# Reordering VectorE's second-product adds against the next block's norm, fold and operand-sum steps

## The edit

Four edits in DVE's order of issue; no instruction is added, dropped or resized. At p = 1 the two `fnorm` steps of the first quarter of the next block's operands go from ahead of `part(q + 1, "1")` to behind `fin(q, "22")`, one on either side of `fin(q + 1, "11")`, and `fcenter(b + 1, 1, 0)` goes behind that add. At p = 0 `fold_c(b + 1, 0, 0)` goes from ahead of `fin(q, "12")` to behind `fin(q, "22")`. The operand sum `sums(b + 1, 4)` goes from the end of the block to behind the last tile's `fin(q, "22")`, in the first group of the next block.

```diff
@@ -1231,6 +1231,8 @@
                         elif q >= 0:
                             fin(q, "22")
+                            if p == 0:
+                                sums(b, 4)
                         d11(g)
@@ -1260,11 +1262,10 @@
                         resid(q, "U")
-                        if nxt:
-                            fold_c(b + 1, 0, 0)
                         fin(q, "12")
                         fin(q, "22")
                         if nxt:
+                            fold_c(b + 1, 0, 0)
                             fold_a(b + 1, 0, 1, 0)
@@ -1318,19 +1319,18 @@
                         part(q, "U")
-                        if nxt:
-                            fnorm(b + 1, 0, 0)
-                            fnorm(b + 1, 0, 1)
                         part(q + 1, "1")
                         fin(q, "12")
                         fin(q, "22")
                         if nxt:
+                            fnorm(b + 1, 0, 0)
+                        fin(q + 1, "11")
+                        if nxt:
+                            fnorm(b + 1, 0, 1)
                             fcenter(b + 1, 1, 0)
-                        fin(q + 1, "11")
+                        fin(q, "21")
                         if nxt:
                             fcenter(b + 1, 1, 1)
-                        fin(q, "21")
-                        if nxt:
                             fnorm(b + 1, 1, 0)
@@ -1373,7 +1373,6 @@
                             sums(b + 1, 2)
-                            sums(b + 1, 4)
             q = nblk * 8 - 1
```

More of the change, by code:

```diff
@@ L1327, in vector @@
                         if nxt:
-                            fcenter(b + 1, 1, 0)
+                            fnorm(b + 1, 0, 0)
                         fin(q + 1, "11")
                         if nxt:
-                            fcenter(b + 1, 1, 1)
+                            fnorm(b + 1, 0, 1)
+                            fcenter(b + 1, 1, 0)
                         fin(q, "21")
                         if nxt:
+                            fcenter(b + 1, 1, 1)
                             fnorm(b + 1, 1, 0)
```

## The program it belongs to

```
x = L0_attn_x                                  # 32 x 2048 x 1024
n = layernorm(x)
Q, K, V, G = n @ W_q.T, n @ W_k.T, n @ W_v.T, n @ W_g.T
O = (Q @ K.T * decay mask, in chunks of 32) @ V
x = x + sigmoid(G) * O @ W_o.T + n
n = layernorm(x)
h = gelu(n @ ternary(W1).T + b1)               # 1024 -> 4096
x = x + h @ ternary(W2).T + b2                 # 4096 -> 1024
```

## The kernel as it stood

| | before |
|---|---|
| median of 3 runs, us (lowest to highest) | 2634.17 (2634.01 to 2636.59) |
| profiled execution, us | 2634.78 |
| its span on the slowest core, us | 2633.1 (cores 2628.2 to 2633.1) |
| granted TensorE clock, by core | 0.995 to 0.996 |
| PE busy, us (share of the span) | 2567.1 (97%) |
| DVE busy, us | 1662.5 (63%) |
| ACT busy, us | 1258.9 (48%) |
| DMA read + written, MB | 272.78 + 65.01 |
| second product, `f2` (L597): matmuls, mean ns | 3584, 379 |
| add of a quarter, `fin` (L1222): count, mean ns | 224, 686 |
| chain that ended last: PE / issue / DVE / ACT | 91% / 3% / 2% / 2% |

### Profiler output for the unedited kernel

One profiled execution on the slowest core, in us unless ns is written; L12 is line 12 of the kernel. 1 busy time (PEld: TensorE's weight loads), 2 busy tenths in 40 slices (PEclk: granted clock), 3 DMA queues, 4 the chain that ended last, 5 costly groups with the idle time before them and its releaser, 6 DMA issues.

```text
span 2633.1 us, 41655 instructions; the slowest of 8 cores (2628.2 to 2633.1 us)
## 1 busy us (share of the span) xinstructions
PE 2567.1 (97%) x12486; PEld 1163.6 (44%) x12486; DVE 1662.5 (63%) x2284; ACT 1258.9 (48%) x1811; POOL 81.6 (3%) x123
## 2 busy tenths in 40 slices
PE   5999999999999999999999999999999999999998
PEld 2444444444444444444444444444444444444443
DVE  2554456777777785757657657657657657657544
ACT  2355554544444543553553553553653643643542
POOL 1000000000000000000000000000000000000000
PEclk8999999999999999999999999999999999999999
DMA  9565544544555403224324324334324323423322
GB/s 178 128 185 184 171 150 127 162 140 140 156 156 171 132 26 120 86 80 163 109 80 155 112 87 142 112 94 140 120 93 136 125 92 130 131 86 125 111 86 92
DMA packets 108422, 329.99 MB, mean 125 GB/s; under 512 B 8626, under 2 KB 25266, under 8 KB 100018
## 3 DMA queue, kind: packets, MB, share of 16 engines
q1 hardware_dynamic: 80706, 235.06, 28.3%
q0 software_dynamic: 27504, 92.28, 13.2%
HBM read 272.78 MB, written 65.01 MB: 128 GB/s over the span
## 4 chain that ended last, share of the span: by engine, by line
PE 91%; issue 3%; DVE 2%; ACT 2%; DMA 1%; DVEq 0%; POOL 0%; ACTq 0%; POOLq 0%
PE pb L597 25%; PE pv L566 12%; PE stsq L566 9%; PE pb L524 8%; PE pb L461 8%; PE pb L496 8%; PE psm L566 8%; PE pb L472 8%; DMA prep<-wk_n 1%; PE pv L511 1%; PE pv L483 1%; PE pb L427 1%; DVE acc L1222 1%; ACT t L848 0%; DVE xop L1040 0%
## 5 line engine op out<-in xcount | busy, mean ns | idle before, releaser
L597 PE MATMUL pb<-hop,wur 128*128 128x512 bf16 x3584 | 790.3, 379 | 16.2 <-DVE acc L1222 16.2
L597 PEld LDWEIGHTS pb<-hop,wur 128*128 128x128 fp8e4 x3584 | 349.7, 98 | 444.1 <-issue 29.8
L566 PE MATMUL pv<-xop,wur 128*128 128x512 f16 x1536 | 386.2, 379 | 1.1 <-DVE t L1161 0.2
L566 PE MATMUL stsq<-xop,wur 128*128 128x512 f16 x1024 | 262.5, 378 | 2.2 <-issue 0.9
L566 PE MATMUL psm<-xop,wur 128*128 128x512 f16 x1024 | 262.6, 379 | 1.2 <-ACT t L876 1.1
L496 PE MATMUL pb<-xns,wgs 128*128 128x512 bf16 x1024 | 240.4, 380 | 0.0
L566 PEld LDWEIGHTS pv<-xop,wur 128*128 128x128 fp8e4 x1536 | 146.2, 97 | 189.1 <-issue 20.8
L461 PE MATMUL pb<-xns,wa 128*128 128x512 bf16 x1024 | 225.3, 381 | 1.8 <-ACT wa L736 0.9
L524 PE MATMUL pb<-qs,wos 128*128 128x512 bf16 x1024 | 226.4, 379 | 0.2 <-DVE qs L1118 0.2
L472 PE MATMUL pb<-wvs,xns 128*128 128x512 bf16 x1024 | 223.6, 379 | 0.0
L1184 DVE TENSOR_TENSOR hop<-hop,h 128x512 bf16<-128x512 bf16 x128 | 54.5, 426 | 219.9 <-ACT h L819 219.9
(11 more groups left out here) (126 smaller groups left out, 2907.2 us busy)
## 6 DMA issues: line engine op xcount, KB each, us to landing
wur<-wq SPq DMA_DIRECT2D x256, 448.0 KB, 3.5
stg<-wu_t SPq DMA_DIRECT2D x64, 1024.0 KB, 6.4
xf<-x_t SPq DMA_DIRECT2D x64, 512.0 KB, 5.0
out_t<-acc POOLq DMA_DIRECT2D x31, 1024.0 KB, 6.1
xmid<-xmo SPq DMA_DIRECT2D x16, 1024.0 KB, 9.8
xr<-xmid POOLq DMA_DIRECT2D x32, 512.0 KB, 5.9
wq<-wt POOLq DMA_DIRECT2D x32, 448.0 KB, 5.3
xb<-xmid POOLq DMA_DIRECT2D x7, 2048.0 KB, 21.6
```

Of the source, the lines that this page charges most:

```text
L566: mm = e.matmul(bank[:], w[:, OP[P], kc, :], xop[:, OP[P], kc, :], start=(P in (1, 2, 5) and kc == 0), stop=(kc == 3), skip_group_check=True)
L597: mm = e.matmul(bank[:], wur[unit_2(q, k // 4) % RING][:, OP[P], k % 4, :], hop[:, k, OP[P], :], start=(P in (1, 2, 5) and k == 0), stop=( ...
```

## On the chip

About level: a run takes 0.49% less time than it did.

The changed kernel takes 2622.28 us (median of 4 runs) against 2634.59 us for the kernel before in the same comparison: 12.3 us less, ratio 0.9951 with a 95% interval of 0.9931 to 0.997. It is faster, and inside the range that was forecast.

What follows compares the result with a forecast made beforehand. TensorE was taken to bound the feed-forward stage; 7 x (1.33 + 0.55 + 0.52) = 16.8 us, bounded by 16.2 measured, was counted as 15.3 because some fold wait may stay, giving 2619 us, range 2616 to 2627.

Steps and rivals of the forecast that it cites:

- First tile at p = 1: Feed-forward stage: with two norm steps no longer ahead of the quarter "22" add, TensorE's 1.33 us wait per block goes.
- Block end: At the end of a feed-forward block, one of two operand sums leaves, so TensorE's 0.55 us wait goes.
- the forecast's ceiling: Feed-forward stage: the gain is bounded by TensorE's 22 measured waits for VectorE's quarter adds, 16.2 us together.
- First tile at p = 0: Feed-forward stage: the fold step (0.68 us) leaves, so the 0.52 us wait goes, with under 0.1 us to spare.
- One block stands for seven: Three waits read in one feed-forward block, 2.40 us, repeat in the seven blocks with a successor, giving 16.8 us.
- The moved steps delay later adds: On VectorE, the moved steps delay later adds, which have microseconds of slack; VectorE's total work stays the same.

## Review

### Why the prediction was right on the whole and wrong in one of its three terms

The main cause of the gain is that TensorE's fourth product of a tile no longer waits for an add of VectorE that stood behind steps nobody needed yet. With the norm steps' move alone the kernel took 2625.26 us, 9.6 less than before; with the operand sum's move alone 2629.9, 5.0 less; with both, and the fold step where it was, 2620.27, 14.6 less.

- *First tile at p = 1: the wait of 1.33 us a block goes, 9.3 us in all.* Right. The add is early afterwards (it waits 0.23 us for TensorE itself), and with this move alone 9.6 us came off.
- *Block end: the wait of 0.55 us goes, 3.9 us in all.* Right, but too small: with this move alone 5.0 us came off. That time's interval, 2.4 to 7.4 us, would hold 3.9 too; the trace decides. A matmul's recorded end lies 0.379 us behind its start, while the next can start 0.217 behind it, so a wait hides 0.16 us under the recorded end of the matmul ahead of it. From start to start the stop was 0.92 us before and 0.21 after: 7 x (0.55 + 0.16) = 5.0. The Trainium skill (Perfetto Trace Analysis, section "Tensor Engine Instruction (MATMUL, LD_WEIGHTS)") says that the end of a matmul in the profile is estimated from its size and a delay of SBUF, not observed. The trace agrees, with 0.379 against 0.217. For the same reason the forecast's ceiling, 16.2 us by the list, was none: with the whole change and, besides, one other step between three of VectorE's steps and those that wait for them, 16.1 us came off, although one listed wait of 1.0 us is left and TensorE still waits at the statistics.
- *First tile at p = 0: the fold step leaves, the wait of 0.52 us goes, 3.6 us in all, some of which may stay.* This is the step that failed. The listed wait went, and the kernel lost: with the fold's move alone it took 2639.02 us against 2636.45 (ratio 1.0025, and the runs that it counts do not overlap). The forecast asked when TensorE reaches the add and did not ask for whom TensorE stops next. Some seven microseconds later it stops at the statistics matmul (the sums of columns for the next block's layer norm) for VectorE's second fold result, and that was the last to come before the change too: in all seven blocks the matmul started 0.68 us behind the end of the fold, and so it did in every changed kernel (0.77 in the first block of two of them), whether TensorE had shown 0.01 us of idle time ahead of it or 0.8. The list of waits did not show it, because only 0.17 us of TensorE's time was lost there, about as much as the recorded end covers: the 32 matmuls of 7.07 us that began at 1694.22 put the start of their last at 1700.91, and the statistics matmul came at 1701.30, 0.39 behind it in place of 0.217. With VectorE pacing this stretch, freeing the add could only move the wait down the line. What it cost was two stalls of 0.18 us, because two steps came to stand right behind the step for whose semaphore they wait: 0.39 us a block, 2.7 us in all, measured 2.6. With the whole change kept, the fold step in its new place and such steps set apart by one other step, the kernel took 2618.79 us.
- *One block stands for seven.* Only in part. The block that was read had the largest of the seven p = 0 waits (0.5 us); the others were 0.2 to 0.4, so the seven add up to 2.1 us and not 3.6. And 1.0 us of the list's 16.2 lies in the last block, which the change does not reach. By the list the three terms come to 9.2 + 3.9 + 2.1 = 15.2 us; that this is close to the 15.3 that was counted is luck, since the forecast took its discount for another reason.
- *The moved steps delay later adds, but those have slack.* Right for the adds; the reader that had none was not an add.

The forecast of 2619 us, 15.3 us below before, lies 3 us under the measured time. Of the 15.3, 13.2 were for the first two terms and 2.1 were left for the fold. Measured, the first two brought 14.6 us together, 1.4 more, and the fold cost 2.6, which is 4.7 worse; that the two errors partly cancel is luck. Had the fold been counted as a loss of 2.7 us, and the other two terms been taken with the hidden 0.16 us, the sum would have been 7 x (1.33 + 0.16) + 7 x (0.55 + 0.16) - 2.7 = 12.7 us less, against 12.3 measured.

What stays open: why the statistics matmul needs 0.68 us from the end of the fold, where the second product's matmul needed 0.25 from the end of the add (1794.51 to 1794.76). The matmul stands behind a row of several semaphore waits, with that for the fold first; whether another order of these waits would regain the difference was not tried.

### What to carry to other kernels

Before a wait on the critical engine is removed, follow that engine to its next stop and ask who releases it there: if the same busy engine does, the wait moves on, and what makes that engine's row of steps longer can be paid in full, as the 0.39 us a block were here. When VectorE's steps are reordered, keep at least one other step between a step and the one that waits for its result: each pair left back to back cost 0.18 us here. A start-to-start distance longer than the usual one shows a wait that a list of idle time misses, since recorded matmuls overlap.

### What the runs showed of the hardware

A VectorE step that waits for the semaphore of the step right ahead of it starts 0.18 us later than one that has another step in between (0.78 against 0.60 us from start to start for a 128x512 addition), in every kernel here that has such a pair. The Trainium skill (VectorE: DVE Perf Modes, section "Rules for kernel authors") advises for chained operations to lower the number of operations and not that of semaphores. No run here changed either number; only the order of the steps cost or saved time. The same page of the Trainium skill (section "The DRAIN you can't avoid") reports that a semaphore behind each of eight copies cost nothing extra; no run here measured the semaphore without the wait, but the wait on it, back to back, put 0.18 us ahead of each of two steps a block, and the kernel with the fold step's move alone, which brings these two pairs, took 2.6 us more.

The same fold result released ScalarE 0.09 us after its recorded end (1695.21 + 0.68 = 1695.89 to 1695.98, in the changed kernel) and TensorE 0.68 us after it (1696.57):

```profile
1695.98 3.71 ACT L686 ACTIVATE fsq<-xb 128x2048 bf16<-128x2048 bf16 x2 [1.17 <-DVE ffold L984]
```

Which part of TensorE's 0.68 us is the row of waits was not measured by itself.
